# Bias-row transfers issued by ScalarE, two GpSimd fills moved, and new orders in an eight-core attention and FFN kernel

## The chip, the cores and the metric

The kernel runs on the eight cores of one Trainium2 chip. Each core takes 4 of the 32 batches and has its own copy of the program; there is no traffic between cores, and every core loads all the weights. The metric is the device time of the slowest core, in microseconds.

## What is computed

The reference, cut to what matters (D = 256, 16 heads of 16, sequence 128, both feed-forward widths 1024):

```python
h = layernorm(x)
a = mha(h, h, h, s_*, mask_s)              # self-attention, mask [1,1,128,128]
h = ln1(h + a)
a = mha(h, ctx, ctx, c_*, mask_b)          # cross-attention, mask [B,1,1,128]
h = ln2(h + a)
h = ln3(h + relu(h @ ff_w1 + ff_b1) @ ff_w2 + ff_b2)
x = x + tanh(g_xattn) * h
q = act_quant(layernorm(x))                # per row, to 8-bit steps
gate, up = silu(q @ tern(w_gate)), q @ tern(w_up)
x = x + tanh(g_ffn) * (act_quant(gate * up) @ tern(w_down))
# mha: softmax((q k^T) / 4 with masked scores -1e9) v, all projections with biases
# tern(w): round(w / mean|w|) clipped to -1..1, times mean|w|
```

## The kernel before

Each core has four batches, in two groups (g = 0, 1) of two blocks (b or k = 0, 1) of 128 tokens. The work is cut into steps, named `group:stage.step.block.part`. Stage A is self-attention, B cross-attention, C the first feed-forward part, E the quantised one, and `set` the preparation of constants and weights, once for both groups. The steps of one block of A or B are: the projections Ap.Q, Ap.K, Ap.V (from the transposed input Ap.T), four smax (scores for the row maximum, VectorE reduces them to nm), M (transpose of the maxima), two scores (scores again, ScalarE exponentiates into e and ehi, GpSimd makes elo = e - ehi), two values, O (transpose), W (output projection, residual and statistics) and N (normalisation). For layer norms GpSimd takes the reciprocal root (lrs, L1444) of what VectorE leaves in lve.

The order of steps is written out by hand for each engine, in `ORDER` for TensorE (PE), ScalarE (ACT), VectorE (DVE), GpSimd (POOL) and the queue of SyncE (SP). Every engine runs its list strictly in that order and waits on semaphores where a step needs another engine's result. `BANK` says which of three PSUM banks (lin_A, lin_B, lin_C) a step's result takes; the steps of one bank take turns in TensorE's order. `FILL` puts unused matmuls (identity times identity, L688) ahead of a step, 62 in all; their result is overwritten. TensorE computes fp32 products, which the profile shows as two matmul records each, and fp16 products for the scores.

The biases: eight bias vectors, 2816 numbers, are loaded as 22 rows of 128 (bq, ScalarE's first transfer). VectorE's step set.rows (L1131, L1132) scales and splits them into fp16 halves bhi and blo. Two transfers, brows<-e, put the halves into the first two partitions of brows, which GpSimd has cleared (L1410, the ninth constant). GpSimd's set.spread (L1435) then reorders the first 1024 columns for the heads: brows_qk. TensorE adds the Q and K biases of group 0 from there (L727), inside Ap.Q, Ap.K and Bp.K, Bp.Q:

```python
for m in range(DC):
    products(dst, ..., DC, end=False)
    if g == 0 and m == 0:
        eng.wait_ge(u_spread, 1)
    mm = bias(dst, ("s_b" if s == "A" else "c_b") + name.lower(), m * P, P, T)
```

SP's order begins, behind three transfers written ahead of the list (x of group 0; late, the weight pair of s_wq and s_wk; cx of group 0), with x of group 1, then set.rows (the two bias transfers), then the weight pairs 2, 4 and 6: w_AVO (s_wv, s_wo), late (c_wq, c_wk) and w_BVO (c_wv, c_wo), 512 KB each. The input tensors of the projections are then spread over the partitions by four transfers for each of Q and K (Ap.inQ, Ap.inK: stk_Q, stk_K). ScalarE's queue has six small transfers ahead of its list: the biases, three of masks, bvcol (value biases) and graw (gates).

GpSimd has eight constants that all engines wait for (to `ones`, L1404), then set.const: brows, level, one16, eight16, ident_huge (the scaled identity for the mask, L1414) and xrow (the mask row, L1415), and behind these the first reciprocal root. Set.heads (L1418 to L1431) fills the value and head constants. ScalarE's set.w.n and VectorE's copies of the same name reorder the weights of Q and K by heads; set.zero.n fills the unused partitions of stk_Q and stk_K.

Of the kernel before, what the change touches and what calls it, by code (L numbers as in the profile page):

```python
# [66 lines left out]
def evacuates(step):  # L67
# [20 lines left out]
    [("set", n) for n in ("const", "spread", "heads", "rows", "mask", "gate", "scales")]  # L88
# [27 lines left out]
        0:set.mean.0 1:Bp.V 1:A.smax.1.2 0:Bp.T 1:A.scores.0.1 1:A.smax.1.3 0:Bp.Q 0:set.mean.1
        1:A.values.0.0 1:A.M.1 1:A.scores.1.0 1:A.values.0.1 1:Bp.K 1:A.scores.1.1 1:A.O.0
        1:A.values.1.0 0:B.smax.0.0 0:B.smax.0.1 1:A.W.0 0:B.smax.0.2 0:B.smax.0.3 1:A.values.1.1
        0:B.smax.1.0 0:B.M.0 1:A.O.1 1:A.W.1 0:B.scores.0.0 0:B.smax.1.1 0:set.mean.2 0:B.smax.1.2
        0:B.smax.1.3 1:Bp.T 0:B.scores.0.1 1:Bp.Q 0:B.M.1 0:B.values.0.0 0:B.scores.1.0 0:B.values.0.1  # L120
        0:B.O.0 0:B.scores.1.1 0:B.W.0 1:B.smax.0.0 1:B.smax.0.1 1:B.smax.0.2 1:B.smax.0.3
# [253 lines left out]
def build(nc, x, ctx_t, mask_row, mask_col, mask_s, gates, w, out):  # L375
    with ExitStack() as stack:
# [227 lines left out]
        def _(eng):  # L604
# [31 lines left out]

            def prepare(what, n=0):

                if what == "rows":
                    eng.wait_ge(u_const, N_FIRST + 1)  # L640
                    for q, part in enumerate((bhi, blo)):
                        eng.wait_ge(u_split, q + 1)
# [898 lines left out]
```

## Time and profile before

| | |
|---|---|
| three timed runs | 170.67, 171.44, 172.43 us; median 171.44 |
| the profiled execution | 172.88 us, of which 171.1 are the span of its slowest core (core 1) |
| spans of the eight cores | 166.2 to 171.1 us |
| busy on core 1 | TensorE 141.9, VectorE 115.8, ScalarE 98.9, GpSimd 72.1 us |
| bytes moved by a core | 14.30 MB |

The time of a run is that of its slowest core, launch and end included; the span is counted from the first to the last instruction of a core. All rows below come from the profiled execution, and from core 1 where no other is named. In the rows PE is TensorE's matmul, ACT ScalarE, DVE VectorE, POOL GpSimd, and SPq and ACTq the DMA issues of SyncE and ScalarE. L numbers are lines of the kernel.

### The profile page before, as it was taken

To read this page: it belongs to the slowest core of one execution; us is meant where nothing else is said; L and a number is where in the kernel's file an instruction comes from. 1 tells how busy PE (TensorE), PEld (TensorE's weight loads), DVE (VectorE), ACT (ScalarE), POOL (GpSimd) and SP (SyncE) were. 2 spreads that over 40 slices of the span, in tenths; PEclk is the share of its full clock that TensorE was granted. 3 is DMA by queue.
4 is the path that set the end of the run, shared out by engine and by line. 5 is a ranking of instruction groups with operands and counts; after the bars stand their busy time and mean duration, and the time that the engine had idled before them with its cause. 6 is when DMAs were issued, how large, how long until landed. Compare 5 with 4: busy or idle time off the path is not lost.

```text
span 171.1 us, 3943 instructions; the slowest of 8 cores (166.2 to 171.1 us)
## 1 busy us (share of the span) xinstructions
PE 141.9 (83%) x1520; PEld 107.7 (63%) x1520; DVE 115.8 (68%) x305; ACT 98.9 (58%) x130; POOL 72.1 (42%) x126
## 2 busy tenths in 40 slices
PE   0155959799999999998998799998999769968682
PEld 0123847467777887775776489996879329733351
DVE  2520462878457795269924788689699889798971
ACT  1450286869657889999699617624561244432452
POOL 7509500006873397561478634912864311221000
PEclk9999999999999999999999999999999999999999
...
GB/s 134 174 178 226 87 114 216 190 118 199 138 340 360 90 5 56 185 168 89 0 5 121 0 4 0 6 4 0 0 4 0 0 4 0 4 33 0 0 31 61
DMA packets 8022, 14.30 MB, mean 84 GB/s; under 512 B 1454, under 2 KB 6212, under 8 KB 7365
## 3 DMA queue, kind: packets, MB, share of 16 engines
...
q8 instruction: 12, 0.20, 0.5%
q10 hardware_dynamic: 611, 0.15, 0.5%
...
HBM read 9.32 MB, written 0.52 MB: 58 GB/s over the span
## 4 chain that ended last, share of the span: by engine, by line
PE 55%; issue 14%; DVE 13%; POOL 8%; ACT 8%; DVEq 0%; POOLq 0%; ACTq 0%
PE lin_B L711 9%; PE st L860 4%; PE st L862 4%; PE lin_B L719 4%; PE lin_A L711 4%; PE smax L830 4%; PE lin_C L711 3%; PE st L855 2%; PE smax L826 2%; ACT ehi L1056 2%; PE smax L823 2%; DVE late L1327 2%; PE lin_C L719 2%; POOL lrs L1444 2%; PE smax L688 1%
## 5 line engine op out<-in xcount | busy, mean ns | idle before, releaser
L1455 POOL TENSOR_TENSOR elo<-e,ehi 128x256 f16<-128x256 f32 x64 | 44.3, 723 | 33.5 <-ACT ehi L1056 33.4
L1444 POOL TENSOR_TENSOR lrs<-lve,neghalf 128x1 f32<-128x1 f32 (+1 forms) x18 | 10.8, 600 | 36.7 <-DVE lve L1182 36.7
L860 PE MATMUL st<-stk_Q,stk_K 128*128 128x128 f16 x128 | 16.9, 219 | 0.8 <-ACT ehi L1056 0.5
L1220 DVE TENSOR_REDUCE nm_A<-smax 128x4 f32<-128x512 f32 x16 | 10.7, 686 | 5.3 <-PE smax L830 5.1
L1220 DVE TENSOR_REDUCE nm_B<-smax 128x4 f32<-128x512 f32 x16 | 10.7, 685 | 4.5 <-PE smax L830 4.2
L860 PEld LDWEIGHTS st<-stk_Q,stk_K 128*128 128x128 f16 x128 | 12.5, 98 | 1.6 <-ACT ehi L1056 0.7
L830 PEld LDWEIGHTS smax<-stk_K,stk_Q 128*128 128x128 f16 x128 | 9.8, 98 | 5.4
L830 PE MATMUL smax<-stk_K,stk_Q 128*128 128x128 f16 x128 | 12.4, 219 | 0.0
L879 PE MATMUL av<-vhi_all,ehi 128*128 128x17 f16 x128 | 11.1, 171 | 0.0
L719 PE MATMUL lin_B<-w,late 128*128 128x256 f16 x96 | 11.1, 273 | 0.0
L882 PE MATMUL av<-vhi_all,elo 128*128 128x17 f16 x128 | 11.1, 170 | 0.0
L1054 ACT ACTIVATE e<-st 128x1024 f32<-128x1024 f32 x8 | 8.2, 1020 | 4.8 <-PE st L862 4.8
L879 PEld LDWEIGHTS av<-vhi_all,ehi 128*128 128x128 f16 x128 | 10.2, 96 | 0.5
L719 PEld LDWEIGHTS lin_B<-w,late 128*128 128x128 f16 x96 | 9.3, 98 | 1.2
L1054 ACT ACTIVATE e<-st,xcol 128x1024 f32<-128x1024 f32 x8 | 8.9, 1107 | 2.1 <-PE st L862 2.1
L882 PEld LDWEIGHTS av<-vhi_all,elo 128*128 128x128 f16 x128 | 10.0, 95 | 0.0
L711 PE MATMUL lin_C<-hT_A,w_AQ 128*128 128x256 f32 x16 | 6.0, 520 | 3.7 <-ACT hT_A L585 3.7
L862 PE MATMUL st<-mT_A,head_row 128*128 128x128 bf16 x64 | 8.9, 219 | 0.0
L1056 ACT ACTIVATE ehi<-st,xcol 128x1024 f16<-128x1024 f32 x8 | 8.8, 1105 | 0.0
L764 PE MATMUL lin_C<-ident,h 128*128 128x128 f32 x8 | 1.7, 350 | 7.9 <-DVE h L1373 7.9
L1056 ACT ACTIVATE ehi<-st 128x1024 f16<-128x1024 f32 x8 | 8.1, 1016 | 0.0
L862 PE MATMUL st<-mT_B,head_row 128*128 128x128 bf16 x64 | 8.0, 219 | 0.0
...
## 6 DMA issues: line engine op xcount, KB each, us to landing
...
late<-in_pairs SPq DMA_DIRECT2D x2, 512.0 KB, 7.5
...
```

Of the source, the lines that this page charges most:

```text
L711: mm = eng.matmul(dst, lhs(k), rhs(k), start=(start and k == 0), stop=(end and k == n_k - 1))
L719: mm = eng.matmul(dst, lhs(a, k), rhs(b, k), start=False, stop=(end and k == n_k - 1 and n == 2))
L830: mm = eng.matmul(bank[:, i * P:(i + 1) * P], stk[g, "Q"][:, h, tok], stk[g, "K"][:, h, tok], start=False, stop=True, skip_group_check=True)
L860: eng.matmul(dst, stk[st_.g, "K"][:, h, tok], stk[st_.g, "Q"][:, h, tok], start=(s == "B"), stop=False, skip_group_check=True)
L862: mm = eng.matmul(dst, head_row[:, h, :], mT[s][:, b, :], start=False, stop=True, skip_group_check=True)
L879: eng.matmul(dst, high_e, vhi[s][st_.g][:, b, h, :], start=True, stop=False, skip_group_check=True)
L882: mm = eng.matmul(dst, low_e, vhi[s][st_.g][:, b, h, :], start=False, stop=True, skip_group_check=True)
L1054: eng.activation(e32[:, (n - 1) % 2, :], st[:, :], ACT.Exp, scale=SCORE, bias=mask)
L1056: eng.activation(ehi[:, (n - 1) % NE, :], st[:, :], ACT.Exp, scale=SCORE, bias=mask).then_inc(st_drained, 1)
L1220: eng.tensor_reduce(nm[s][:, b, 4 * part:4 * part + 4], smax[(turn - 1) % 2][:, :].rearrange("p (h k) -> p h k", h=4), AX_X, ALU.max, nega ...
L1444: eng.tensor_tensor(lrs[n][:, a:b], lve[n][:, a:b], neghalf[:, 0:b - a], ALU.pow).then_inc(ln_rstd[n], 1)
L1455: eng.tensor_tensor(elo[:, (k - 1) % NE, at], e32[:, (k - 1) % 2, at], ehi[:, (k - 1) % NE, at], ALU.subtract).then_inc(elo_ready, 1)
```

## The change

Four things are done together.

The two transfers of the bias rows leave SP's list and become ScalarE's first step, behind its table load and the first exponential. SP's list begins with pair 2 (w_AVO), x of group 1, pair 6 (w_BVO) and pair 4 (late), with no wait ahead of any of them.

The scaled identity and the mask row leave set.const for a step of their own, set.huge, with a semaphore u_huge; it stands behind set.heads. VectorE's set.mask and TensorE's first smax wait for it instead of for the last constant.

All five orders are written anew. On TensorE 0:Bp.V and 0:set.bv.0 now stand directly behind 0:Ap.K, ahead of 1:Ap.T. On ScalarE set.zero.0 is ahead of set.w.0, set.gate is much earlier. GpSimd's C.base of group 0 moves up between A.W.0 and A.W.1.

Most steps get another PSUM bank, and the unused matmuls are distributed anew, 64 in all.

```diff
-        A.W.0 Ap.K B.O.1 Bp.Q Bp.T C.F.1.0 C.T.0 C.T.1 E.DN.1.0 E.DN.1.2 E.GU.0.0 E.GU.0.3 E.GU.1.0
-        E.TQ.0 set.bv.1
+        A.M.1 Ap.Q B.M.0 B.M.1 B.O.0 B.W.0 Bp.K C.F.0.0 C.T.1 E.DN.0.1 E.DN.1.2 E.GU.0.0 E.GU.0.3
+        E.GU.1.0 E.TQ.0 set.bv.0 set.mean.2
...
     "PE": """
-        0:Ap.T 0:Ap.Q 0:Ap.V 0:Ap.K 1:Ap.T 1:Ap.Q 1:Ap.K 0:Bp.V 0:A.smax.0.0 0:A.smax.0.1 0:A.smax.0.2
-        0:A.smax.0.3 0:set.bv.0 0:A.M.0 0:A.smax.1.0 0:A.scores.0.0 0:A.smax.1.1 0:A.smax.1.2 0:set.bv.1
+        0:Ap.T 0:Ap.Q 0:Ap.V 0:Ap.K 0:Bp.V 0:set.bv.0 1:Ap.T 1:Ap.Q 1:Ap.K 0:A.smax.0.0 0:A.smax.0.1
+        0:A.smax.0.2 0:A.smax.0.3 0:set.bv.1 0:A.M.0 0:A.smax.1.0 0:A.smax.1.1 0:A.scores.0.0
...
     "ACT": """
-        0:set.w.0 0:set.zero.0 0:Ap.T 0:Ap.Q 0:set.w.1 0:Ap.K 0:Ap.V 0:set.w.5 1:Ap.T 0:set.zero.1
-        1:Ap.Q 0:set.zero.2 0:Bp.V 1:Ap.K 0:set.bv.0 0:set.zero.3 0:A.M.0 0:set.bv.1 0:A.scores.0.0
+        0:set.rows 0:set.zero.0 0:set.w.0 0:Ap.T 0:Ap.Q 0:set.bv.0 0:set.w.1 0:Ap.V 0:Ap.K 0:Bp.V 1:Ap.T
+        0:set.gate 0:set.bv.1 0:set.w.5 0:set.zero.1 1:Ap.Q 1:Ap.K 0:set.zero.2 0:set.w.4 0:A.M.0
...
     "DVE": """
-        0:set.rows 0:Ap.norm 0:Ap.N 0:set.w.0 0:set.w.1 1:Ap.norm 0:Ap.Q 1:Ap.N 0:set.w.4 0:Ap.K 0:Ap.V
-        0:set.mask 1:Ap.Q 0:set.w.5 0:Bp.V 0:A.smax.0.0 0:A.smax.0.1 0:A.smax.0.2 0:A.smax.0.3 1:Ap.K
+        0:set.rows 0:Ap.norm 0:Ap.N 0:set.w.0 1:Ap.norm 0:Ap.Q 0:set.w.1 0:Ap.V 1:Ap.N 0:Ap.K 0:set.w.5
+        0:set.mask 0:set.bv.0 1:Ap.Q 0:Bp.V 0:A.smax.0.0 0:A.smax.0.1 1:Ap.K 0:A.smax.0.2 0:A.smax.0.3
...
-        1:E.GU.0.0 0:E.DN.0.2 1:C.apply.1 1:E.norm.1 1:E.GU.0.1 1:E.quant.1 1:E.GU.0.2 1:E.GU.0.3
+        0:E.DN.0.2 1:C.apply.1 1:E.norm.1 1:E.GU.0.0 1:E.GU.0.1 1:E.quant.1 1:E.GU.0.2 1:E.GU.0.3
...
     "POOL": """
-        0:set.const 0:Ap.norm 0:set.spread 1:Ap.norm 0:set.heads 0:A.scores.0.0 0:A.scores.0.1
-        0:A.scores.1.0 0:A.scores.1.1 0:A.W.0 0:A.W.1 1:A.scores.0.0 1:A.scores.0.1 1:A.scores.1.0
+        0:set.const 0:Ap.norm 0:set.spread 1:Ap.norm 0:set.heads 0:set.huge 0:A.scores.0.0
+        0:A.scores.0.1 0:A.scores.1.0 0:A.scores.1.1 0:A.W.0 0:C.base 0:A.W.1 1:A.scores.0.0
...
     "SP": """
-        0:set.load.x 0:set.rows 0:set.load.2 0:set.load.4 0:set.load.6 0:Ap.inQ 0:Ap.inK 0:set.load.8
-        1:Ap.inQ 1:Ap.inK 0:set.load.ln 0:set.bv.0 0:set.bv.1 0:set.load.10 0:set.load.9 0:set.load.cx
+        0:set.load.2 0:set.load.x 0:set.load.6 0:set.load.4 0:Ap.inQ 0:Ap.inK 0:set.bv.0 0:set.load.8
+        1:Ap.inK 1:Ap.inQ 0:set.load.ln 0:set.bv.1 0:set.load.10 0:set.load.11 0:set.load.cx
...
-                        eng.wait_ge(u_const, N_CONST)
+                        eng.wait_ge(u_huge, 2)
...
+                elif what == "rows":
+                    eng.wait_ge(u_const, N_FIRST + 1)
+                    for q, part in enumerate((bhi, blo)):
+                        eng.wait_ge(u_split, q + 1)
+                        eng.dma_start(brows[q:q + 1, :], part).then_inc(u_brow, 16)
...
-                    const(eng.tensor_scalar(ident_huge[:, :], ident[:, :], HUGE, None, ALU.mult))
-                    const(eng.memset(xrow[:, :, :], 0.0))
                     assert n_const[0] == N_CONST
+                elif what == "huge":
+                    eng.tensor_scalar(ident_huge[:, :], ident[:, :], HUGE, None, ALU.mult).then_inc(u_huge, 1)
+                    eng.memset(xrow[:, :, :], 0.0).then_inc(u_huge, 1)
```

## Rows read from the trace of the kernel before

**Rows 1.** The page's first part: busy us, share of the span, instructions
```profile
PE 141.9 (83%) x1520; PEld 107.7 (63%) x1520; DVE 115.8 (68%) x305; ACT 98.9 (58%) x130; POOL 72.1 (42%) x126
```

**Rows 2.** The table of cores: span, mean granted TensorE clock
```profile
core 0: 167.9 us, clock 0.986
core 1: 171.1 us, clock 1.000
core 2: 166.2 us, clock 1.000
```

**Rows 3.** Line 1435 on core 0, then core 2: ns, first and last start us
```profile
L1435 POOL COPY brows_qk<-brows x1: 1890/1890/1890, 9.9 to 9.9; 128x1024 f16<-128x1024 f16 x1
...
L1435 POOL COPY brows_qk<-brows x1: 1891/1891/1891, 9.5 to 9.5; 128x1024 f16<-128x1024 f16 x1
```

**Rows 4.** Timeline, core 1, first 25 us: start us, us, engine, line, operation
```profile
5.02 0.20 ACT L980 ACTIVATE warm<-eps_col 128x1 f32<-128x1 f32 x1
5.03 0.56 POOL L1414 TENSOR_SCALAR ident_huge<-ident 128x128 bf16<-128x128 f32 x1
...
5.65 0.52 POOL L1415 MEMSET xrow<- 128x512 bf16 x1
6.26 0.73 POOL L1444 TENSOR_TENSOR lrs<-lve,neghalf 128x2 f32<-128x2 f32 x1
...
8.25 1.91 ACT L993 ACTIVATE stk_Q<-ident 64x2048 f32<-64x2048 f32 x1
10.18 0.60 ACT L585 ACTIVATE hT_A<-lin_C 128x512 f32<-128x512 f32 x1
...
13.02 1.88 POOL L1435 COPY brows_qk<-brows 128x1024 f16<-128x1024 f16 x1 [6.03 <-DMA brows<-e]
...
14.96 0.40 PE L727 MATMUL lin_C<-level,brows_qk 128*128 128x256 f16 x1 [2.04 <-POOL brows_qk L1435]
...
23.67 0.28 DVE L1123 TENSOR_SCALAR e<-e 128x256 f32<-128x256 int32 x1
```

**Rows 5.** Busy us of each engine in stretches, core 1
```profile
35.00:135.00 100.00, 95.54 (x1227) 76.40 (x1227) 73.04 (x189) 68.17 (x86) 54.48 (x81) 1.00 0.35 80
135.00:171.10 36.10, 26.41 (x201) 16.79 (x199) 28.17 (x79) 14.01 (x24) 6.01 (x15) 1.00 0.05 16
```

**Rows 6.** Timeline of DMA issues, core 1: start us, us of issue
```profile
2.12 0.43 SPq L652 DMA_DIRECT2D x<-in_x  x1
...
3.04 0.66 ACTq L978 DMA_DIRECT2D graw<-in_gates  x1
...
4.21 1.78 SPq L643 DMA_DIRECT2D brows<-e  x2
...
6.63 0.42 SPq L615 DMA_DIRECT2D late<-in_pairs  x1
7.09 1.25 SPq L615 DMA_DIRECT2D w_BVO<-in_pairs  x1
```

**Rows 7.** Us to landing: x (both), late (issued 6.6), then the page's DMA issues
```profile
DMA to landing us min/median/max: 3.1/5.8/8.4
...
DMA to landing us min/median/max: 8.6/8.6/8.6
...
w_BVO<-in_pairs SPq DMA_DIRECT2D x1, 512.0 KB, 9.4
...
graw<-in_gates ACTq DMA_DIRECT2D x1, 1.0 KB, 9.6
```

**Rows 8.** Timeline, core 1: the two gaps of TensorE, idle before in brackets
```profile
24.09 1.10 PE L711 MATMUL lin_C<-hT_A,w_AQ 128*128 128x256 f32 x4 [1.85 <-ACT hT_A L585]
...
31.97 0.39 PE L823 MATMUL smax<-mask_add,ident_huge 128*128 128x512 bf16 x1 [1.14 <-DVE nm_A L1220]
```

**Rows 9.** The chain that ended last, core 1: start us, us, what
```profile
44.91 0.86 PE smax L688 x4
...
130.15 1.40 POOL x L1493 x2
```

More of the change, by code:

```diff
@@ L87 @@
 PREPARE = (
-    [("set", n) for n in ("const", "spread", "heads", "rows", "mask", "gate", "scales")]
+    [("set", n) for n in ("const", "huge", "spread", "heads", "rows", "mask", "gate", "scales")]
     + [("set", "zero", n) for n in range(2 * NG)] + [("set", "w", n) for n in (*HEADS_APART, 8, 9)] + [("set", "load", n) for n in ("x", "cx", "ln", 2, 4, 6, *range(8, 13))] + [("set", "bv", i) for i in range(2)]
@@ L116 @@
[L116 to L121, printed above, removed]
@@ new lines @@
+        0:A.smax.1.2 1:Ap.V 0:A.scores.0.1 0:A.smax.1.3 0:A.M.1 0:A.values.0.0 0:A.scores.1.0
+        1:A.smax.0.0 0:A.values.0.1 1:A.smax.0.1 1:A.smax.0.2 0:A.scores.1.1 0:A.O.0 1:A.smax.0.3
+        1:A.smax.1.0 0:Bp.K 1:A.M.0 0:A.W.0 0:A.values.1.0 0:A.values.1.1 1:A.smax.1.1 1:A.smax.1.2
+        0:A.O.1 1:A.smax.1.3 0:A.W.1 1:A.scores.0.0 1:Bp.V 0:Bp.T 1:A.scores.0.1 1:A.M.1 0:Bp.Q
+        0:set.mean.0 1:A.values.0.0 1:A.scores.1.0 1:Bp.K 0:set.mean.1 1:A.values.0.1 1:A.scores.1.1
+        1:A.O.0 1:A.values.1.0 0:B.smax.0.0 0:B.smax.0.1 1:A.W.0 0:B.smax.0.2 0:B.smax.0.3
@@ new lines @@
+        1:A.values.1.1 1:A.O.1 0:B.smax.1.0 0:B.M.0 1:A.W.1 0:B.scores.0.0 0:B.smax.1.1 0:B.smax.1.2
+        1:Bp.T 0:B.scores.0.1 0:B.smax.1.3 1:Bp.Q 0:B.M.1 0:B.values.0.0 0:B.scores.1.0 0:B.values.0.1
+        0:set.mean.2 0:B.O.0 0:B.scores.1.1 0:B.W.0 0:B.values.1.0 1:B.smax.0.0 1:B.smax.0.1
+        1:B.smax.0.2 1:B.smax.0.3 0:B.values.1.1 1:B.smax.1.0 1:B.M.0 1:B.smax.1.1 0:B.O.1 0:B.W.1
+        0:C.T.0 1:B.scores.0.0 0:C.F.0.0 0:C.F.0.1 1:B.scores.0.1 1:B.smax.1.2 0:C.T.1 1:B.smax.1.3
@@ L148 @@
-        0:set.mask 1:Ap.Q 0:set.w.5 0:Bp.V 0:A.smax.0.0 0:A.smax.0.1 0:A.smax.0.2 0:A.smax.0.3 1:Ap.K
-        0:A.M.0 0:set.bv.0 0:A.smax.1.0 0:A.smax.1.1 0:A.smax.1.2 0:A.smax.1.3 0:set.bv.1 0:A.M.1
-        0:set.w.8 1:A.smax.0.0 1:Ap.V 0:A.values.0.1 1:A.smax.0.1 1:A.smax.0.2 1:A.smax.0.3 1:A.smax.1.0
-        0:Bp.K 1:A.M.0 0:A.values.1.1 0:A.W.0 0:A.N.0 0:A.W.1 0:A.N.1 1:A.smax.1.1 0:set.w.9 1:Bp.V
-        1:A.smax.1.2 0:set.mean.0 1:A.smax.1.3 0:set.mean.1 1:A.M.1 0:Bp.Q 1:A.values.0.1 0:set.gate
@@ new lines @@
+        0:set.mask 0:set.bv.0 1:Ap.Q 0:Bp.V 0:A.smax.0.0 0:A.smax.0.1 1:Ap.K 0:A.smax.0.2 0:A.smax.0.3
+        0:A.M.0 0:set.bv.1 0:A.smax.1.0 0:A.smax.1.1 0:set.w.8 0:A.smax.1.2 0:A.smax.1.3 0:set.w.4
+        0:A.M.1 1:Ap.V 1:A.smax.0.0 0:A.values.0.1 1:A.smax.0.1 1:A.smax.0.2 0:set.gate 1:A.smax.0.3
+        1:A.smax.1.0 1:A.M.0 0:A.W.0 0:A.values.1.1 1:A.smax.1.1 0:Bp.K 0:A.N.0 0:A.W.1 0:A.N.1
+        1:A.smax.1.2 1:A.smax.1.3 1:Bp.V 1:A.M.1 0:Bp.Q 0:set.mean.0 0:set.w.9 0:set.mean.1
+        1:A.values.0.1 1:Bp.K 0:B.smax.0.0 0:B.smax.0.1 1:A.W.0 0:B.smax.0.2 1:A.values.1.1 0:B.smax.0.3
@@ new lines @@
+        1:A.N.0 0:B.M.0 0:B.smax.1.0 1:A.W.1 1:A.N.1 0:set.clip.0 0:B.smax.1.1 0:B.smax.1.2 0:B.smax.1.3
+        0:B.M.1 1:Bp.Q 0:B.values.0.1 0:set.mean.2 0:set.clip.1 0:B.W.0 1:B.smax.0.0 1:B.smax.0.1
+        1:B.smax.0.2 1:B.smax.0.3 0:B.values.1.1 0:set.clip.2 0:B.N.0 0:set.scales 1:B.M.0 1:B.smax.1.0
+        0:C.T.0 1:B.smax.1.1 0:B.W.1 0:B.N.1 0:C.F.0.0 0:C.F.0.1 1:B.smax.1.2 0:C.T.1 1:B.smax.1.3
+        0:C.F2.0 0:C.stats.0 1:B.M.1 1:B.values.0.1 0:C.apply.0 0:E.norm.0 0:C.F.1.0 0:E.quant.0 1:B.W.0
@@ L637, in prepare @@
             def prepare(what, n=0):
[L639 to L642, printed above, removed]
-                        eng.dma_start(brows[q:q + 1, :], part).then_inc(u_brow, 16)
-                elif what == "bv":
+                if what == "bv":
                     at = BCOL["s_bo" if n == 0 else "c_bo"]
```

91 lines of the change are left out of this document (40 added, 51 removed).

## Prediction

> **What bounds the kernel now.** I read the engine totals first: TensorE is busy 141.9 of 171.1 us, far ahead of VectorE with 115.8 [rows 1]. So 29 us of the span are TensorE's idle time, and the question is where they lie. The second view is the table of cores: the eight programs are the same, yet their spans run from 166.2 to 171.1 us [rows 2]. The third view explains that spread: GpSimd's copy brows_qk<-brows (the step set.spread, L1435) starts at 9.9 us on core 0, at 9.5 on core 2 [rows 3] and at 13.02 on core 1, the slowest [rows 4]. Span less this start is 158.0, 156.7 and 158.1 us. Whatever delays that one copy delays the whole core by as much; nothing later takes it up. The reason is in the timeline of the start [rows 4]: TensorE's projection 0:Ap.Q runs its first products and then waits for the spread bias rows (matmul L727 at 14.96, just behind the 1.88 us copy), and every later TensorE step stands behind Ap.Q in its order. From 35 to 135 us TensorE is busy 95.5 of 100 us; the remaining waits are in the tail, where it is busy 26.4 of 36.1 us [rows 5].
>
> What does the copy wait for? For the two small bias transfers brows<-e. SP issues them at 4.21 us, 1.78 us for both [rows 6], and they have landed only at about 13.0. Reading issue times [rows 6] together with times to landing [rows 7] gives the order of arrival on core 1: the second half of x, issued by SP at 2.12, lands at 2.1 + 8.4 = 10.5; graw, 1 KB, issued by ScalarE at 3.04, lands at 3.0 + 9.6 = 12.6; the bias rows at 13.0; then late (the Q and K weights of the second attention) at 6.6 + 8.6 = 15.2, and w_BVO at 7.1 + 9.4 = 16.5. They land in the order of issue, over both queues: a transfer of 1 KB on ScalarE's queue needs 9.6 us because the large transfers that SP had issued before it come first.
>
> **The change, part by part.**
>
> Bias rows to ScalarE, three loads ahead of them. Today SP issues x (second half), then the bias rows, then the three weight pairs of 512 KB. In the new order SP issues w_AVO, x, w_BVO and late straight behind its three opening transfers, at 0.42 to 0.43 us each [rows 6], so all of them are out at about 2.1 + 4 x 0.43 = 3.9 us. ScalarE can issue the bias rows only behind its table load and its first exponential, which ends at 5.02 + 0.20 = 5.22 us [rows 4]. The VectorE split and the memset that they also wait for are done before that. So the bias rows, issued ahead of 1.5 MB today, are issued behind it. If landing follows issue, they come last: at the place where w_BVO lands now, 16.5 instead of 13.0, a delay of 3.5 us. That landing includes a late issue: SP spent 1.25 us on w_BVO where 0.42 is usual [rows 6], 0.8 us of which would not recur, so the delay is 2.7 to 3.5; I take 3.0. The other end is no delay: if ScalarE's queue is independent of SP's, the rows only follow graw, which lands at 12.6. I stay near the upper end because the landing of graw itself, far behind its size, is the row nearest to the disputed case.
>
> ScalarE's own cost. Two issues, 1.78 us by SP's row [rows 6], put set.zero.0 (1.91 us) at 7.0 to 8.9; set.w.0, a copy no longer than hT_A's 0.60 or so (an estimate from that row), now comes behind it, and the evacuation of 0:Ap.T at about 9.5 against 10.18 now [rows 4]. TensorE starts Ap.Q's products at about 10.4 and still waits for the copy, so this costs and gains nothing. If the bias rows came as early as 9.5, this path would be level with them.
>
> Scaled identity and mask row moved. They are 0.56 + 0.52 us of GpSimd between the other constants and the first reciprocal root, which starts at 6.26 [rows 4]. The root can move forward by 1.1 us at most, and h and Ap.T with it. All of this ends ahead of the wait for the bias rows: nothing on the path. In their new place, behind set.heads, the only users are VectorE's set.mask, at 23.67 [rows 4], and TensorE's smax products, later still. The copy ends at 14.9, so 8.8 us lie between, in which GpSimd does a root and set.heads, a handful of fills and copies. The work of 1.1 us fits, cost nothing; with that cover gone, set.mask and what VectorE has behind it would come up to 1.1 us later.
>
> Orders of the first 35 us. Behind 0:Ap.K TensorE now does 0:Bp.V and set.bv.0 before 1:Ap.T. Today it waits 1.85 us between 1:Ap.T and 1:Ap.Q, because ScalarE evacuates K, V and a weight copy first [rows 8]; in the new ScalarE order only short evacuations stand there, and what remains is one evacuation, 0.6 us, and the two hand-overs, 1.0 us in all: 0.85 gained. The second gap, 1.14 us before smax.0.2 for VectorE's maximum [rows 8], came from Bp.V's lower half standing ahead of the maximum on VectorE; that half now is done while TensorE is in 1:Ap.Q. The K half of group 1 (0.69 us) takes its place between the second and third maximum, so I count 0.8 gained and 0.45 lost again. Together 1.2 us gained, with 0 and 2 as ends.
>
> Unused matmuls: 64 instead of 62. Four cost 0.86 us [rows 9], so two more are 0.4 us of TensorE, all of it on the path where TensorE is bound.
>
> The rest of the orders, and the banks. The same steps on the same engines; the sum of work is unchanged, and from 35 to 135 us TensorE is bound by it. C.base of group 0 (two GpSimd operations, 1.40 us [rows 9]) now stands between the two roots of A.W, with VectorE's values, res and statistics of block 1 between the two: nothing, at most 1.4 us where the second root is ready early. set.gate goes earlier on VectorE, where it waits for ln_all, with the evacuations and maxima of group 1 queued behind it; that load is issued at about the same place as now: nothing, unless it is late. In the tail 1:E.GU.0.0 now follows 1:E.norm.1 on VectorE. VectorE is busy 28.2 of 36.1 us there [rows 5], so little can be won by order. I take 0 with 1.5 us either way, since the trace of before cannot show the new waits.
>
> **The sum.** 3.0 - 1.2 + 0.4 + 0 = +2.2 us. The profiled execution took 172.88 us around its span of 171.1 and is 0.8% above the median of the three timed runs, 171.44, inside their range (170.67 to 172.43); the difference is applied to the median: 171.44 + 2.2 = 173.6 us. The delay is that of the slowest core. Since all eight read their loads in the same first 16 us, the others are delayed too, and the same core or its like stays last.
>
> **The rivals.** First, **the queues are independent**, and the bias rows lose nothing by going out behind SP's loads: they land behind graw, at 13.0 as today. Then 0 - 1.2 + 0.4 gives 170.6 us, not slower. For it speaks that the issuer of the small transfers is another engine with its own queue (q10) and that these are tiny. Against it speaks graw: with a queue of its own it should not have needed 9.6 us. This rival decides from the point at which the copy starts no later than 14 us on the slowest core. The Trainium skill, "DMA: Bandwidth & Descriptors", section "Queues, rings and completion order", says that each DMA engine takes turns between the queues it has work for, a packet at a time; by that rule the bias rows would not stand behind all of SP's loads, and the time would be this rival's. The landing order above fits it less well than a common line, but does not exclude it, because the issues of the two queues alternate in the trace of before.
>
> Second, **SP is held back**: with many transfers outstanding it stalls, as it did for w_BVO [rows 6], and the last load goes out behind the bias rows. They then land where late does now, at 15.2: 2.2 - 1.2 + 0.4 gives 172.8 us.
>
> Third, **the new order of the tail works** in the independent case too: of TensorE's 36.1 - 26.4 = 9.7 idle us after 135 us [rows 5] it recovers 1.5, which gives 170.6 - 1.5 = 169.1 us. In favour is that the last block's norm and quant come ahead of a 0.7 us product on VectorE; against it that VectorE has few gaps there.
>
> **How the numbers follow.** The forecast has 0.45 (173.6, itself 172.0 to 175.2 by the bounds of its terms), the independent queues 0.25 (170.6), SP held back 0.12 (172.8), independent queues with a better tail 0.15 (169.1), and 0.03 is left for a stall that nothing here shows. One per cent, about what a measurement of this kernel can tell from no change, is 1.7 us: faster is below 169.7, slower above 173.2. Slower gets most of the forecast, a third of SP held back and the rest: 0.44. Faster gets the third rival and a little of the first: 0.19. Within 1% is 0.37. The range from 169.3 to 175.0 leaves out the better part of the third rival and the top of the forecast, together 0.2.
>
> **What would show it.** In the profile after: the copy L1435 starts at about 16 us on the slowest core (right), or at 13 or below (the first rival). ScalarE's two issues stand at 5.2 to 7.0. graw still takes 9 us or more to land, and w_BVO lands before the copy starts. Span less the start of the copy falls from 158 to about 157, if the orders of the first 35 us give what I say: a gap of about 1.0 us before 1:Ap.Q, and less than 0.5 before the third smax product. If that difference is 155 or less, the later orders are worth more than I allowed; if it is over 159, they cost. The forecast is wrong above all if landing does not follow issue across the two queues.

## The result, and the profile after

The changed kernel takes 172.52 us (median of 20 runs, 171.80 to 176.23), the kernel before on the same chips 171.88 us (20 runs): the ratio is 1.0067, 95% interval 1.0038 to 1.0096, so 1.15 us slower (0.65 to 1.65). Ratios here and below leave out slow executions (over 1.5% above the fastest, some with a lower granted clock on one die), so a ratio is not the quotient of the two medians. The prediction was 173.6 us, 2.2 us slower.

The profile shown here is of an execution that took 174.63 us, 2.1 us over the median; the reason is in its rows (core 3, below), and the ratio does not rest on it. First the page's totals, then the cores:

```profile
PE 142.3 (82%) x1522; PEld 108.1 (63%) x1522; DVE 116.6 (68%) x305; ACT 99.8 (58%) x130; POOL 70.5 (41%) x126
```

```profile
core 0: 169.0 us, clock 1.000
...
core 3: 172.6 us, clock 1.000
...
core 6: 168.1 us, clock 1.000
```

TensorE has 0.4 us more to do than in [rows 1], and the cores lie between 168.1 and 172.6 us where they lay between 166.2 and 171.1 [rows 2]. The fastest core lost 1.9 us, the slowest 1.5.

The copy that holds up the start, on core 0, as in [rows 3] (that of core 3 is in the timeline below):

```profile
L1436 POOL COPY brows_qk<-brows x1: 1885/1885/1885, 13.8 to 13.8; 128x1024 f16<-128x1024 f16 x1
```

Over the eight cores it starts at 13.0 to 14.8 us, 14.1 in the mean; before it was 9.5 to 13.0, 11.1 in the mean. That is 3.0 us later in the mean and 1.7 at the latest core. Now the timeline of the first 17 us on core 3, with what answers to [rows 4] and [rows 6]:

```profile
3.08 0.44 SPq L615 DMA_DIRECT2D w_BVO<-in_pairs  x1
3.08 0.51 ACTq L973 DMA_DIRECT2D graw<-in_gates  x1
3.56 0.54 SPq L615 DMA_DIRECT2D late<-in_pairs  x1
3.62 1.28 ACT L975 ACT_TABLE_LOAD   x1 [3.62 <-issue]
...
4.21 0.88 ACTq L991 DMA_DIRECT2D brows<-e  x1
...
5.13 0.78 ACTq L991 DMA_DIRECT2D brows<-e  x1
...
14.64 1.88 POOL L1436 COPY brows_qk<-brows 128x1024 f16<-128x1024 f16 x1 [8.18 <-DMA brows<-e]
...
16.58 0.40 PE L722 MATMUL lin_A<-level,brows_qk 128*128 128x256 f16 x1 [5.36 <-POOL brows_qk L1436]
```

The bias rows go out at 4.21 and 5.13 us, the first while ScalarE's table load (3.62 to 4.90) runs, so at the very time at which SP issued them before. All three weight pairs are out ahead of them, by 4.1 us on this core. GpSimd waits 8.18 us for them (6.03 before), TensorE 5.36 (2.04 before). The landings that answer to [rows 7] (us; the maximum of the first row is `late`, issued at 3.56):

```profile
DMA to landing us min/median/max: 5.4/8.3/11.2
...
w_BVO<-in_pairs SPq DMA_DIRECT2D x1, 512.0 KB, 10.3
...
graw<-in_gates ACTq DMA_DIRECT2D x1, 1.0 KB, 10.5
```

So w_BVO is there at 13.4, graw (1 KB) at 13.6, late at 14.8 and the bias rows at 14.6. The last of the weights lands at 14.8 here where [rows 6, 7] put it at 16.5, but core 1 of the kernel before is the late one of its execution: over the eight cores the last pair landed at 13.8 to 16.5 us, 15.2 in the mean, and now at 13.7 to 15.0, 14.5 in the mean. That is 0.7 us earlier, though the last pair is issued about 3 us earlier. The windows show what is special about core 1; the kernel before on core 1, then on core 2, then the changed kernel on core 3, from 10 us on (columns: stretch, length, busy us of PE, PEld, DVE, ACT, POOL, granted clock, DMA share, GB/s):

```profile
10.00:12.00 2.00, 1.12 (x3) 0.97 (x4) 1.16 (x6) 0.75 (x2) 0.00 (x0) 1.00 0.40 143
12.00:14.00 2.00, 0.92 (x3) 0.20 (x1) 0.00 (x0) 0.00 (x0) 0.98 (x1) 1.00 1.02 402
```

```profile
10.00:12.00 2.00, 2.00 (x6) 1.41 (x6) 1.34 (x3) 0.00 (x0) 1.90 (x2) 1.00 1.05 225
```

```profile
10.00:12.00 2.00, 1.22 (x3) 0.41 (x2) 0.37 (x2) 0.00 (x0) 0.00 (x0) 1.00 1.00 322
12.00:14.00 2.00, 0.00 (x0) 0.00 (x0) 0.78 (x6) 0.00 (x0) 0.00 (x0) 1.00 0.53 208
```

On core 1 the DMA engines were half idle around 10 us (share 0.40). SP's wait for the bias rows alone does not do that: with the same issues the other seven cores stood at 0.83 to 1.11. But such a gap is found only where SP's loads wait: on core 1 here, on cores 4 and 6 of experiment 3 below (0.28 and 0.29 from 8 to 10 us) and on core 6 of experiment 4 (0.40), and these are cores with the latest copies. In the changed kernel and in experiments 1 and 2 no core is under 0.6 from 8 to 12 us. What picks the core is not shown.

**What the orders do.** The stretches are cut where TensorE ends 0:Ap.Q, 0:A.W.1, 1:A.W.1, 0:B.W.1, 1:B.W.1, 1:C.F2.1 and its last step. Kernel before, core 4, then the changed kernel, core 0, both at the full clock:

```profile
15.12:54.53 39.41, 35.87 (x341) 27.46 (x341) 24.86 (x52) 27.82 (x38) 13.88 (x23) 1.00 0.84 189
54.53:78.03 23.50, 22.61 (x265) 17.44 (x264) 15.84 (x39) 21.79 (x24) 13.55 (x18) 1.00 0.57 112
78.03:100.91 22.88, 20.95 (x271) 15.89 (x270) 15.45 (x41) 15.64 (x20) 12.93 (x20) 1.00 0.16 25
100.91:132.10 31.19, 29.89 (x431) 26.07 (x430) 26.18 (x77) 14.94 (x23) 16.41 (x26) 1.00 0.01 2
132.10:146.47 14.37, 12.05 (x114) 8.57 (x113) 12.66 (x38) 6.08 (x11) 3.53 (x9) 1.00 0.01 1
146.47:165.97 19.50, 14.81 (x92) 8.60 (x91) 15.76 (x42) 7.92 (x14) 2.49 (x6) 1.00 0.07 21
```

```profile
18.03:57.32 39.29, 37.01 (x353) 28.30 (x352) 26.66 (x56) 28.09 (x38) 16.13 (x27) 1.00 0.83 192
57.32:78.68 21.36, 20.75 (x253) 16.45 (x251) 14.44 (x36) 19.32 (x23) 11.81 (x18) 1.00 0.55 103
78.68:99.60 20.92, 19.17 (x250) 14.60 (x250) 13.53 (x35) 17.97 (x19) 11.75 (x18) 1.00 0.21 43
99.60:133.11 33.51, 32.70 (x456) 28.48 (x458) 28.31 (x83) 16.02 (x25) 17.04 (x28) 1.00 0.01 2
133.11:146.19 13.08, 11.31 (x109) 8.01 (x108) 12.30 (x38) 4.91 (x9) 2.02 (x4) 1.00 0.00 1
146.19:166.36 20.17, 15.40 (x92) 8.63 (x91) 16.00 (x43) 8.92 (x15) 3.67 (x9) 1.00 0.06 21
```

Each stretch holds other steps than its counterpart, so lengths are not compared one by one, but idle time is (length less TensorE's busy time). Before: 3.54, 0.89, 1.93, 1.30, 2.32, 4.69, in all 14.67 us. After: 2.28, 0.61, 1.75, 0.81, 1.77, 4.77, in all 11.99. Of the 2.68 us gained, 1.26 lie ahead of 0:A.W.1 and 1.42 behind it. Busy time rose by 0.17 us (136.18 to 136.35). In the first 20 us behind 0:Ap.Q, to about where the forecast's 35 us end, TensorE idles 1.63 us instead of 3.20. The two gaps of [rows 8] on core 1, ahead of 1:Ap.Q and of the third smax:

```profile
28.40 1.13 PE L706 MATMUL lin_A<-hT_A,w_AQ 128*128 128x256 f32 x4 [1.13 <-DVE carrier L1147]
...
33.79 0.39 PE L683 MATMUL smax<-identb 128*128 128x512 bf16 x1 [0.35 <-DVE nm_A L1220]
```

1.85 became 1.13, 1.14 became 0.35. What ends the first is no longer an evacuation of ScalarE (hT_A, done at 27.91) but the last operation of set.bv.0 on VectorE (carrier, at 28.29), which frees the bank lin_A.

**A wait that was not there before.** On core 3, from 28 us:

```profile
28.69 0.56 SPq L607 DMA_DIRECT2D late<-in_ff_w  x1
...
38.87 1.91 ACT L981 ACTIVATE w<-late 128x2048 f16<-128x2048 f32 x1 [2.83 <-DMA late<-in_ff_w]
40.68 1.01 ACT L1054 ACTIVATE e<-st 128x1024 f32<-128x1024 f32 x1
...
42.66 0.39 PE L850 MATMUL st<-mask_add,ident_huge 128*128 128x512 bf16 x1 [2.24 <-ACT ehi L1056]
```

The load of ff_w1 goes out at 28.69 (23.15 before on this core), because it now stands behind SP's step 0:set.bv.0, and ScalarE's set.w.8, which needs it, has moved ahead of the first exponential. ScalarE waits 2.83 us, the exponential comes that much later, and TensorE stands 2.24 us. Core 5 has the same with 0.83 us of TensorE, the other six have none. Span less start of the copy is 158.0 us on core 3 and 155.1 to 156.5 on the others.

### The profile page after: what moved, and what is told of

The parts are those of the page before. It is cut to its first block, busy times and chain, and to the rows that moved or that the text cites. A ratio compares the mean times of both kernels' runs of the same rounds, so it can differ in the third digit from the quotient of the medians.

```text
span 172.6 us, 3940 instructions; the slowest of 8 cores (168.1 to 172.6 us)
## 1 busy us (share of the span) xinstructions
PE 142.3 (82%) x1522; PEld 108.1 (63%) x1522; DVE 116.6 (68%) x305; ACT 99.8 (58%) x130; POOL 70.5 (41%) x126
## 4 chain that ended last, share of the span: by engine, by line
PE 40%; issue 19%; POOL 17%; DVE 8%; ACT 7%; DMA 6%; SPq 1%; POOLq 0%; DVEq 0%
POOL elo L1456 12%; PE lin_B L714 8%; DMA late<-in_ff_w 6%; PE lin_C L714 3%; PE lin_B L706 3%; POOL lrs L1445 2%; PE st L857 2%; PE lin_C L683 2%; PE lin_A L714 2%; PE st L855 2%; PE lin_A L706 1%; PE smax L825 1%; ACT e L1054 1%; PE lin_B L683 1%; ACT ehi L1056 1%
## 5 line engine op out<-in xcount | busy, mean ns | idle before, releaser
L1456 POOL TENSOR_TENSOR elo<-e,ehi 128x256 f16<-128x256 f32 x64 | 42.1, 689 | 37.6 <-ACT ehi L1056 37.6
L855 PEld LDWEIGHTS st<-stk_Q,stk_K 128*128 128x128 f16 x128 | 12.5, 98 | 0.7 <-ACT ehi L1056 0.2
L1220 DVE TENSOR_REDUCE nm_A<-smax 128x4 f32<-128x512 f32 x16 | 10.4, 684 | 2.6 <-PE smax L825 2.6
L1220 DVE TENSOR_REDUCE nm_B<-smax 128x4 f32<-128x512 f32 x16 | 10.6, 686 | 1.6 <-PE smax L825 1.3
L877 PE MATMUL av<-vhi_all,elo 128*128 128x17 f16 x128 | 11.3, 170 | 0.0
L874 PEld LDWEIGHTS av<-vhi_all,ehi 128*128 128x128 f16 x128 | 10.5, 97 | 0.8 <-POOL elo L1456 0.3
L759 PE MATMUL lin_C<-ident,h 128*128 128x128 f32 x16 | 2.9, 315 | 7.4 <-DVE h L1373 7.4
L850 PE MATMUL st<-mask_add,ident_huge 128*128 128x512 bf16 x16 | 6.1, 379 | 3.1 <-ACT ehi L1056 2.2
L1206 DVE SCALAR_TENSOR_TENSOR qk_AQ<-lin_A,qk_AQ 128x512 f16<-128x512 f32 x2 | 1.4, 691 | 10.1 <-ACT qk_AQ L1039 10.1
## 6 DMA issues: line engine op xcount, KB each, us to landing
late<-in_w_up SPq DMA_DIRECT2D x1, 1024.0 KB, 11.3
```

The source lines that it names most:

```text
L855: eng.matmul(dst, stk[st_.g, "K"][:, h, tok], stk[st_.g, "Q"][:, h, tok], start=(s == "B"), stop=False, skip_group_check=True)
L874: eng.matmul(dst, high_e, vhi[s][st_.g][:, b, h, :], start=True, stop=False, skip_group_check=True)
L877: mm = eng.matmul(dst, low_e, vhi[s][st_.g][:, b, h, :], start=False, stop=True, skip_group_check=True)
L1220: eng.tensor_reduce(nm[s][:, b, 4 * part:4 * part + 4], smax[(turn - 1) % 2][:, :].rearrange("p (h k) -> p h k", h=4), AX_X, ALU.max, nega ...
L1456: eng.tensor_tensor(elo[:, (k - 1) % NE, at], e32[:, (k - 1) % 2, at], ehi[:, (k - 1) % NE, at], ALU.subtract).then_inc(elo_ready, 1)
```

## The experiments

Twelve kernels ran, each against the kernel before on the same chip. Lines of the orders are cut in the diffs to the words that matter. Copy starts below are the mean and the latest of eight cores of the profiled execution.

**1. The issuer alone.** Kernel before; ScalarE issues the bias rows, SP's loads no longer stand behind them.

```diff
-        0:set.load.x 0:set.rows 0:set.load.2 0:set.load.4 0:set.load.6
+        0:set.load.x 0:set.load.2 0:set.load.4 0:set.load.6
...
-        0:set.w.0 0:set.zero.0 0:Ap.T 0:Ap.Q
+        0:set.rows 0:set.w.0 0:set.zero.0 0:Ap.T 0:Ap.Q
```

> The kernel before with one thing changed: ScalarE issues the two bias transfers, SP no longer does, and SP's three weight loads follow its second half of x without a wait. Place in line (the bias rows stand behind what either queue has issued before them): copy L1435 starts 2 to 3 us later than before on most cores, at 13 to 15 us, and the time rises by as much as the slowest core's copy is late, about 1.7 to 3 us, to a ratio of 1.010 to 1.018. Independent queues: the copy starts at 9.5 to 13 us as before and the ratio is 1.000.

Measured: 175.87 us, ratio 1.0195 (1.0122 to 1.0268), 3.4 us slower, a little above the range expected. Copy at 14.2 (latest 15.4).

**2. The place alone.** Kernel before; SP still issues the bias rows, but behind the three pairs.

```diff
-        0:set.load.x 0:set.rows 0:set.load.2 0:set.load.4 0:set.load.6
+        0:set.load.x 0:set.load.2 0:set.load.4 0:set.load.6 0:set.rows
```

> The kernel before with SP still issuing the bias transfers, but behind the three weight loads. Place in line: late by the whole 1.5 MB ahead of it on its own queue, copy at 14 to 17 us, ratio 1.015 to 1.025, at or above what ScalarE's issue gives. If the issuing queue were what matters, SP's queue would give the copy at 9.5 to 13 us and ratio 1.00.

Measured: 176.06 us, ratio 1.0244 (1.0186 to 1.0302). Copy at 14.9 (latest 15.9). With the old issuer the loss is as large.

**3. ScalarE issues, SP is held.** As 1, but SP waits ahead of the three pairs until ScalarE has issued both rows.

```diff
                 if what == "rows":
-                    eng.wait_ge(u_const, N_FIRST + 1)
-                    for q, part in enumerate((bhi, blo)):
-                        eng.wait_ge(u_split, q + 1)
-                        eng.dma_start(brows[q:q + 1, :], part).then_inc(u_brow, 16)
+                    eng.wait_ge(u_go, 1)
...
+                        eng.dma_start(brows[q:q + 1, :], part).then_inc(u_brow, 16)
+                    eng.activation(gone[:, :], eps_col[:, 0:1], ACT.Exp).then_inc(u_go, 1)
```

> The kernel before with the bias rows issued by ScalarE as its first step, behind a wait of SP: SP's three weight pairs go out only once ScalarE has issued both, as in the kernel before where SP's own issues hold them back. If the place in the common line sets the landing, the issuer does not matter: copy at 9.5 to 13 us, ratio 0.997 to 1.004. If a transfer issued by ScalarE is slower as such (the kernel before with the issuer changed and the loads not held took 1.0195), 1.01 to 1.02.

Measured: 171.82 us, ratio 1.0010 (0.9970 to 1.0050). Copy at 10.6 (latest 11.8). The issues on core 1 of experiment 3, and the copy on core 4, its latest, and, from experiment 1, the issues and the copy on core 1, its latest:

```profile
4.21 0.89 ACTq L994 DMA_DIRECT2D brows<-e  x1
...
6.19 0.33 SPq L616 DMA_DIRECT2D w_AVO<-in_pairs  x1
...
L1439 POOL COPY brows_qk<-brows x1: 1882/1882/1882, 11.8 to 11.8; 128x1024 f16<-128x1024 f16 x1
```

```profile
4.04 0.61 SPq L615 DMA_DIRECT2D w_BVO<-in_pairs  x1
...
4.50 2.33 ACTq L991 DMA_DIRECT2D brows<-e  x2
...
L1435 POOL COPY brows_qk<-brows x1: 1883/1883/1883, 15.4 to 15.4; 128x1024 f16<-128x1024 f16 x1
```

The same transfers of the same engine and queue; only 1.5 MB of the other queue stand ahead of them or not. That is worth 1.9% of the time. The three together settle it: the place among the issues of both queues sets the landing, the issuer does not.

**4. The changed kernel with the bias rows back on SP.**

```diff
-        0:set.load.2 0:set.load.x 0:set.load.6 0:set.load.4 0:Ap.inQ
+        0:set.load.x 0:set.rows 0:set.load.2 0:set.load.6 0:set.load.4 0:Ap.inQ
...
-        0:set.rows 0:set.zero.0 0:set.w.0 0:Ap.T
+        0:set.zero.0 0:set.w.0 0:Ap.T
```

> The changed kernel with the bias transfers back on SP, ahead of the three weight loads; all new orders, banks, unused matmuls and the moved constants stay. Place in line: the copy starts at 9.5 to 13 us again; what follows the copy takes 155 to 156.5 us as in the changed kernel, so the time falls below both kernels, ratio 0.985 to 0.99. If the gain behind the copy is only the slack of a late start (loads landed meanwhile), span less copy start goes back to 157 to 158 and the ratio is 1.00.

Measured: 168.68 us, ratio 0.9825 (0.9761 to 0.9888), 3.0 us faster than the kernel before and the fastest of all. Copy at 10.0 (latest 11.3). The copy on core 2, its slowest (span 166.7 us):

```profile
L1436 POOL COPY brows_qk<-brows x1: 1886/1886/1886, 10.6 to 10.6; 128x1024 f16<-128x1024 f16 x1
```

Span less copy is 155.2 to 156.2 on all eight cores (156.7 to 159.0 before): the orders gain about 2.5 us by the profile, and by the ratio the change without its place for the bias rows gains 3.0 us (1.9 to 4.1). Against the changed kernel this one is 0.0242 of 171.9 us faster: that the bias rows go out behind SP's loads costs 4.2 us there.

**5. The two fills alone.** Kernel before with the scaled identity and the mask row moved, with their semaphore u_huge.

```diff
-        0:set.const 0:Ap.norm 0:set.spread 1:Ap.norm 0:set.heads 0:A.scores.0.0 0:A.scores.0.1
+        0:set.const 0:Ap.norm 0:set.spread 1:Ap.norm 0:set.heads 0:set.huge 0:A.scores.0.0 0:A.scores.0.1
```

> The kernel before with only the scaled identity and the mask row moved behind set.heads. Both theories that matter here: the first reciprocal root starts 0.6 to 1.1 us earlier (6.26 before), the copy stays where the bias rows' landing puts it (9.5 to 13.0), so the ratio is 1.000, within 0.997 to 1.003. If instead the root and hT_A were on the path on those cores whose bias rows land early, a gain of up to 0.5 us, 0.997.

Measured: 171.74 us, ratio 0.9999 (0.9969 to 1.0029). The reciprocal root starts at 5.74 on core 1 (6.26 before) and the copy at 10.4 (latest 11.6). Nothing gained, nothing lost, as forecast.

**6. set.w.8 behind the first exponential,** ScalarE's half only.

```diff
-        0:set.w.8 0:A.scores.0.0 0:set.zero.3 0:A.scores.0.1
+        0:A.scores.0.0 0:set.w.8 0:set.zero.3 0:A.scores.0.1
```

> The changed kernel with one step of ScalarE moved: set.w.8 (the half weight copy that needs the load of ff_w1) now stands behind 0:A.scores.0.0 instead of ahead of it. If the wait for that load is what made core 3 the slowest of the changed kernel (2.83 us on ScalarE, 2.24 us of it as a gap of TensorE), the gap before 0:A.scores.0.1 goes, span less start of the copy is 155.0 to 156.3 on all eight cores with none at 158, and the time falls by 0.7 to 1.7 us: about 171.2, 0.996 of the kernel before. If the load is late on few executions only, or the wait just moves to the next exponential, the time stays at 1.007 of the kernel before.

Measured: 175.79 us, ratio 1.0227 (1.0188 to 1.0267). Both expectations missed. Core 3's timeline and its waits (us in total, times, longest):

```profile
38.02 1.02 ACT L1054 ACTIVATE e<-st 128x1024 f32<-128x1024 f32 x1 [1.95 <-PE st L857]
...
39.84 1.91 ACT L981 ACTIVATE w<-late 128x2048 f16<-128x2048 f32 x1
...
41.79 2.33 DVE L1136 SCALAR_TENSOR_TENSOR w<-late,w 128x2048 f16<-128x2048 f32 x1 [3.19 <-ACT w L981]
```

```profile
PE lin_A L836 <- DVE nm_A L1220: 2.3, 1, 2.3
```

Ahead of the first exponential ScalarE has 1.95 us with nothing to do. In the changed kernel the 1.91 us copy lies in this hole; moved behind, it stretches a full row of work, and VectorE's half (set.w.8, two maxima queued behind it) waits 3.19 us. TensorE then stands 2.3 us ahead of 0:A.M.1, on every core and not on one. On some cores the wait costs clock besides. Core 4 (span 173.4 us), then core 4 of the changed kernel:

```profile
45.00:48.00 3.00, 2.87 (x35) 2.24 (x33) 0.97 (x2) 0.60 (x2) 2.33 (x4) 0.50 0.72 246
```

```profile
45.00:48.00 3.00, 3.00 (x54) 2.29 (x52) 2.02 (x5) 1.94 (x2) 1.50 (x4) 1.00 1.07 421
```

Behind the wait the granted clock of core 4 is 0.50, up to 51 us. Only core 0 has the same (0.57 from 45 to 48 us), and these two are the slowest cores: their span less copy is 160.3 and 159.4 us, that of the other six 157.0 to 157.5, and in the changed kernel it is about 156. So the wait alone costs some 1.5 us here, and the fall of the clock 2 to 3 us more on the cores that it hits.

**7. Both halves moved,** VectorE's behind 0:A.M.1 and 1:Ap.V.

```diff
-        0:A.smax.1.1 0:set.w.8 0:A.smax.1.2 0:A.smax.1.3 0:set.w.4 0:A.M.1 1:Ap.V
+        0:A.smax.1.1 0:A.smax.1.2 0:A.smax.1.3 0:set.w.4 0:A.M.1 1:Ap.V 0:set.w.8
```

> The changed kernel with set.w.8 moved on both engines: ScalarE's half behind 0:A.scores.0.0 and VectorE's half, which waits for it, behind 0:A.M.1 and 1:Ap.V (with ScalarE's half alone moved, VectorE waited 3.2 us in front of two maxima, TensorE stood 2.3 us ahead of 0:A.M.1 on all cores, and the ratio to the kernel before was 1.023). If the late load of ff_w1 is what made core 3 slowest, no core now waits for it, span less start of the copy is 155.0 to 156.5 on all eight, and the ratio is 0.998 to 1.003. If the slowest core is set by its bias rows alone in most executions, the ratio stays at 1.005 to 1.009. If VectorE's copy is in the way in its new place too, over 1.01.

Measured: 177.55 us, ratio 1.0347 (1.0292 to 1.0402). By the number this is the third expectation, but the cause that the rows name is not VectorE's copy. ScalarE's row is as long as in 6, its half of 0:A.M.1 stands at the end of it, and TensorE waits 2.38 us on core 3 for what follows from that, ahead of 0:A.scores.1.0:

```profile
46.63 0.38 PE L850 MATMUL st<-mask_add,ident_huge 128*128 128x512 bf16 x1 [2.38 <-DVE mT_A L1225]
```

**8. ScalarE's half moved, as in 6, in the kernel of experiment 4.**

> The changed kernel with the bias rows back on SP's queue ahead of the weight pairs, and set.w.8 behind 0:A.scores.0.0. The same with set.w.8 in its place took 0.9825 of the kernel before; there only one core of eight waited for the load of ff_w1, 0.9 us. If that wait costs the slowest core now and then, 0.978 to 0.981; if it was cover enough, 0.982 to 0.984, no change.

Measured: 171.77 us, ratio 0.9996 (0.9966 to 1.0027): the move costs 1.7% here too, again with a wait of 2.3 to 2.5 us on every core and a granted clock of 0.53 behind it on the slowest, core 3 (42 to 45 us). The place of set.w.8 was right; its load was late. Against experiment 6 the place of the bias rows is worth 0.0231, 4.0 us, a second measurement of it in the new orders.

**9. The load of ff_w1 earlier,** in the changed kernel.

```diff
-        0:Ap.inQ 0:Ap.inK 0:set.bv.0 0:set.load.8
+        0:Ap.inQ 0:Ap.inK 0:set.load.8 0:set.bv.0
```

> The changed kernel with SP's load of ff_w1 moved ahead of 0:set.bv.0 (behind 0:Ap.inK), so that it no longer stands behind SP's wait for VectorE's h. It is issued at about 26.5 us instead of 28.7 on core 3. If the missed wait in set.w.8 is what the slowest core of the changed kernel paid, the wait falls from 2.83 us to under 1, span less start of the copy is at most 156.5 on every core, and the ratio comes from 1.0067 to 1.000 to 1.004. If that wait is an event of few executions, the ratio stays at 1.005 to 1.009. If set.bv.0, now 0.6 us later, is in the way instead, 1.01.

Measured: 172.53 us, ratio 1.0046 (1.0019 to 1.0074). On core 3 of its profile:

```profile
25.09 0.58 SPq L607 DMA_DIRECT2D late<-in_ff_w  x1
...
34.46 1.89 ACT L981 ACTIVATE w<-late 128x2048 f16<-128x2048 f32 x1
```

The ratio lies between the two expectations. No core waits for the load any more, and span less copy is 155.1 to 156.2 on all eight. The interval overlaps that of the changed kernel, so the wait is shown in the profiled execution, where it made the slowest core, and its share of the median (0.2% by the two ratios) is not. The long executions point the same way: 8 of the 20 of the changed kernel took 173.3 to 176.2 us, with every core at a granted clock of 0.99 or more; of the ten like that here the longest took 172.9.

**10. The old orders up to 40 us in the kernel of experiment 4,** the new ones behind: on TensorE ahead of 0:A.values.0.0, on ScalarE ahead of 1:Ap.V, on VectorE ahead of 1:A.smax.0.0, with the banks and unused matmuls of each part.

> The changed kernel with the bias rows on SP (0.9825 of the kernel before), and with TensorE's, ScalarE's and VectorE's orders, banks and unused matmuls of the kernel before up to 40 us (up to 0:A.values.0.0, 1:Ap.V and 1:A.smax.0.0), those of the changed kernel behind. If the gain of the orders is made behind 40 us, as the step ends of the two traces say (counted from the end of 0:Ap.Q, 0:A.W.1 ends no earlier than before, 0:B.W.1 of group 0 3.4 to 4.6 us earlier), it stays at 0.980 to 0.986. If the first 35 us give 1.2 us, as the prediction had it, 0.989 to 0.991. If they give all of it, 1.000.

Measured: 183.61 us, ratio 1.0705 (1.0649 to 1.0762), beyond every expectation. It does not tell what it was made for. SP's order was left new, so the load of ff_w1 stands behind 0:set.bv.0, and SP waits 10.9 us there for VectorE's h, which the old order of TensorE brings late. Core 3:

```profile
35.60 0.57 SPq L542 DMA_DIRECT2D late<-in_ff_w  x1
42.70 1.91 ACT L921 ACTIVATE w<-late 128x2048 f16<-128x2048 f32 x1 [5.73 <-DMA late<-in_ff_w]
```

It is the wait that experiment 9 takes out of the changed kernel, twice as long. The clock fell as well: from 45 to 48 us it is 0.50 on cores 0, 3 and 4. From 1:A.W.1 to the end the steps take the time that they take in experiment 4 (87.4 us on core 0 of both), so that part is unchanged by the head; how much the first 40 us give is not shown by a run.

**11. No unused matmuls,** in the kernel of experiment 4: the table of unused matmuls is empty.

> The changed kernel with the bias rows on SP and without any of the 64 unused matmuls; everything that is used is computed. They take 0.215 us each, 13.8 us of TensorE in all. If each costs its time on the path, as the prediction counted the two added ones, the time falls by up to 13.8 us, and by 6 us if half lie in waits (ratio 0.90 to 0.95 of the kernel before). If they lie in waits and hold the clock, TensorE's granted clock shows 0.5 in stretches behind waits where it is 1.0 with them, and the time is level or longer: 0.98 to 1.02.

Measured: 172.39 us, ratio 1.0034 (0.9990 to 1.0077), 3.6 us slower than with the 64. Two stretches of the tail without them (core 0), then the second of them with them (core 3 of experiment 4):

```profile
149.00:152.00 3.00, 1.26 (x6) 0.53 (x6) 2.80 (x8) 0.78 (x2) 1.16 (x3) 0.94 0.00 0
152.00:155.00 3.00, 2.24 (x6) 0.87 (x7) 2.80 (x7) 0.53 (x2) 0.07 (x1) 0.50 0.00 0
```

```profile
152.00:155.00 3.00, 1.75 (x12) 0.88 (x11) 2.44 (x7) 2.04 (x3) 0.29 (x1) 1.00 0.02 5
```

Without them TensorE was busy 1.26 us of the 3 ahead of this stretch, and in it the granted clock is 0.50, the level of 1.2 GHz, where it is 1.00, that of 2.4 GHz, with them. The mean of a core falls to 0.95 to 0.97. The Trainium skill, "TensorE: Matmul & The Clock Gate", "Part 1: The HAM clock gate (the "warmup" mystery)", says that the throttled state is the default and that activity releases it. The trace agrees: 0.50 behind the idle stretch, 1.00 where the unused matmuls fill it.

**12. The small transfers moved behind the bias rows,** in the kernel of experiment 8. The last of the masks, bvcol and graw go out at 4.46 to 5.32 us instead of 2.2 to 3.0.

```diff
-            eng.dma_start(xcol_i[:, :], mask_col).then_inc(u_mask, 16)
-            eng.dma_start(bvcol[:, :, :], w["bv"]).then_inc(u_bv, 16)
-            eng.dma_start(graw[:, :], gates.partition_broadcast(P)).then_inc(u_g, 16)
             eng.wait_ge(u_const, N_FIRST)
             eng.activation(warm[:, :], eps_col[:, 0:1], ACT.Exp)
+            eng.wait_ge(u_split, 2)
...
```

> As the one with the bias rows on SP and set.w.8 moved, and ScalarE's last three small transfers (one of the masks, bvcol and graw) go out behind the warm exponential and the second split, at about 5 us instead of 2.2 to 3.0. If everything lands in the order of issue, what the bias rows wait for is the bulk ahead of them (x and the opening loads), and three small transfers of 1 to 3 KB less ahead of them give at most 0.2 us: the copy starts at 9.5 to 9.8 as before them. If the number of small packets in front is what delays them, the copy starts up to 1 us earlier, and the time is 0.5% lower. In either case graw lands later than the bias rows. A loss would come from bvcol: set.bv.0 needs it only at 20 us, so none is expected.

Measured: 172.18 us, ratio 1.0018 (0.9983 to 1.0053), against 0.9996 for experiment 8: no gain. Copy at 10.2 (latest 12.2) against 9.9 (10.6). That leaves the bulk ahead of them as what the bias rows wait for.

## Why the prediction was right, and where not

The direction was right and the size twice too large: 2.2 us forecast, 1.15 measured. A loss of 0.7% lies below the 1% from which the text counted "slower", and 172.5 us inside the range. The sum is nearer than its terms, and that is luck: the price of the bias rows was set about 1 us too low and the gain of everything else 2.2 us too low, and the two misses partly cancel. By its steps:

**What bounds the kernel: right.** The copy sets the start of each core. As long as TensorE keeps its clock, span less copy moves by at most 2.4 us between the cores of one profile, apart from the one core that waits for its load. Where the clock falls (experiments 6 to 8 and 10 to 12) that difference spreads further.

**The bias rows: mechanism right, +3.0 somewhat small.** They land with the last of the weights issued ahead of them, and experiments 1 to 3 show that their place does it. Four pairs of kernels that differ in that place price it: 3.2 us (experiments 1 and 3), 4.2 (experiment 2 and the kernel before), 4.2 (the changed kernel and experiment 4), 4.0 (experiments 6 and 8). The forecast read the distance on one core, the slowest of one execution, where the bias rows were themselves late: 13.0 to 16.5, 3.5 us. Over the eight cores it was 11.1 to 15.2, 4.1 us. A copy at about 16 on the slowest core was expected; it starts at 14.6, and at 14.8 on the latest. That place moved too: the last pair is issued about 3 us earlier and lands 0.7 us earlier in the mean, about the 0.8 us taken off for the late issue of w_BVO.

**ScalarE can issue only at 5.22: wrong.** It issues at 4.21, beside its own table load. It changed nothing, since the weights were out by then.

**Rival 1, independent queues: refuted.** The Trainium skill's "DMA: Bandwidth & Descriptors", section "Queues, rings and completion order", says that a DMA engine takes turns between the queues it has work for. By that rule the two transfers of 5.5 KB on ScalarE's queue would not stand behind SP's 1.5 MB; between experiments 1 and 3 they do, for 3.6 us, and a 1 KB transfer of ScalarE takes 10.5 us in the profile after. Here the measurement decides; at which point between issue and landing they wait is not shown. **Rival 3** rests on the same condition and falls with it. **Rival 2, SP held back:** all three pairs are out by 4.1 us on core 3; it did not happen.

**The orders of the first 35 us: size about right.** Forecast 1.2 us; TensorE's idle time fell by 1.57 us in the 20 us behind 0:Ap.Q and by 1.26 us to the end of 0:A.W.1, with the two gaps at 1.13 and 0.35 where 1.0 and under 0.5 stood. The first gap is ended by VectorE's set.bv.0 and not by the evacuation that the forecast names, so its size is partly luck. Experiment 10 was to measure this term and does not.

**The rest of the orders: the step that failed.** A term of 0 stood for it, with 1.5 us either way; the idle time says -1.4. It is spread over four stretches (0.28, 0.18, 0.49, 0.55 gained, 0.08 lost). I argued from TensorE being busy 95.5 of 100 us there [rows 5], which leaves only 4.5 us to win, but 0.95 us of that was won, and 0.5 us (0.55 - 0.08) in the tail. The waits that the new orders made there were fewer than those they removed. Experiment 4 gives the whole of the change but the bias rows as -3.0 us (-1.9 to -4.1), where the forecast had -1.2 + 0.4 = -0.8.

**Unused matmuls: +0.4 forecast.** TensorE's busy time rose by 0.17 us. A price per matmul on the path is the wrong model: all 64 together save 3.6 us (experiment 11).

**set.w.8 and its load: missed.** I followed set.gate past its queue but neither the load of ff_w1 behind 0:set.bv.0 nor set.w.8 past the exponential. It cost core 3 of the profile 2.24 us.

**The bounds.** The range of the forecast, "172.0 to 175.2 by the bounds of its terms", is too narrow for them: 2.7 to 3.5, 0 to -2, 0.4 and 1.5 either way add up to 171.0 to 176.8.

**The sum again.** By the ratios it is +4.2 for the place of the bias rows and -3.0 for all the rest, which gives the 1.15 measured by construction; the independent 4.0 of experiments 6 and 8 supports the first term. The pair of profiles agrees in the means of its eight cores: copy +3.0, span less copy -1.9 (157.9 to 156.0, the wait on core 3 included), spans +1.1. Its copy term is smaller because the execution profiled before was a late one, at 172.88 us against a median of 171.88, with a mean copy of 11.1 where experiments 3, 4 and 5, which also have the rows ahead, have 10.6, 10.0 and 10.4.
